# Regrouping the routed tiles of an attention and mixture-of-experts kernel: 2, 4, 5, 4, 1 for 4, 4, 4, 4, with spread units and late clearing

## What was changed

The groups hold 2, 4, 5, 4 and 1 tiles, with 6, 10, 12, 10 and 4 routed units. A group's units are spread evenly over the free places until the next group is ready, where there are more places than units. Each group's clearing is spread over the slots that end 8 slots ahead of its first tile's scatter, from a tile of zeros of its own, and the wait of the first output tile for all clearing goes.

```diff
-GROUP = (4, 4, 4, 4)
+GROUP = (2, 4, 5, 4, 1)
@@ def schedule():
-    free = 0
+    ready = [4 * LAST[g] + (Z_SCAT + 10) // 4 for g in range(GROUPS)]
+    end = ready[-1] + sum(XUNITS)
+    first = 0
     for g in range(GROUPS):
-        m = max(free, 4 * LAST[g] + (Z_SCAT + 10) // 4)
-        for i in range(XUNITS[g]):
-            while m in at:
-                m += 1
-            at[m] = ("X", g, i)
-            m += 1
-        free = m
+        first = max(first, ready[g])
+        spots = [m for m in range(first, end) if m not in at]
+        room = sum(m < ready[g + 1] for m in spots) if g + 1 < GROUPS else 0
+        n = XUNITS[g]
+        for i in range(n):
+            first = spots[i * room // n if room > n else i]
+            at[first] = ("X", g, i)
+        first += 1
     return at
@@
+FILL_AT = {}
+for g in range(GROUPS):
+    begin = 16 * FIRST[g - 1] + Z_SCAT - 8 if g else 6
+    room = 16 * FIRST[g] + Z_SCAT - 8 - begin
+    for r in range(0, ROWS[g], TOK):
+        put(FILL_AT, begin + r * room // ROWS[g], (g, r))
@@
-        zeros = ob[0]
+        zeros = sb("zeros", [P, TOK])
@@ sync engine, each slot z
-                if z >= 6:
-                    for g, r in fills[FILLS * (z - 6):FILLS * (z - 5)]:
-                        fill(g, r)
+                for g, r in FILL_AT.get(z, ()):
+                    fill(g, r)
@@ def f_sq(u):
-                if u == 0:
-                    for g in range(GROUPS):
-                        act.wait_ge(s[f"zfill{g}"], 16 * (ROWS[g] // TOK))
```

More of the change, by code:

```diff
@@ L272, in build @@
             "params_in rest_in br_in w_in0 w_in1 w_row0 w_row1 x_in0 x_in1 x_in2 x_in3 x_in4 x_in5 x_in6 x_in7 x_in8 "
-            "out_done0 out_done1 zsrc zfill0 zfill1 zfill2 zfill3 const pool_set setup_t setup_ev set_d set_a set_p toep_e toep_m toep_d "
+            "out_done0 out_done1 zsrc zfill0 zfill1 zfill2 zfill3 zfill4 const pool_set setup_t setup_ev set_d set_a set_p toep_e toep_m toep_d "
             "wmix wa_ev late_t late_ev late_lo r_sub br_zero br_n br_hi "
@@ L328, in build @@
         N_PARAMS = 16 * (2 + 8 + 2 + 1)
-        FILLS = 2
         block = ctx.enter_context(nc.Block())
@@ L373, in w_bias @@
                   .then_inc(s[f"w_row{i % 2}"], 16)
-            fills = [(g, r) for g in range(GROUPS) for r in range(0, ROWS[g], TOK)]
             def fill(g, r):
```

## The computation

```python
x = x + ln(attn(ln(x), ...))
def moe(xf):                                       # xf = ln(x), [8192, 128]
    shared = gelu(xf @ Wfc_s + bfc_s) @ Wproj_s + bproj_s        # hidden 512
    probs = softmax(xf @ Wr); p, i = top_k(probs, 2); p = p / sum(p)
    gate = zeros([N, 8]).at[arange(N)[:, None], i].add(p)
    routed = 0
    for e in range(8):
        h = gelu(xf @ Wfc[e] + bfc[e]) @ Wproj[e] + bproj[e]
        routed = routed + h * gate[:, e:e + 1]
    return shared + routed
out = x + ln(moe(ln(x)))
```

## The kernel as it stood

| | us |
|---|---|
| median of 3 runs | 980.37 (978.08 to 981.25) |
| profiled execution | 977.32, span 975.5 |
| TensorE busy | 758.9 (78%) |
| VectorE busy | 588.1 (60%) |
| GpSimd busy | 528.8 (54%) |
| ScalarE busy | 421.1 (43%) |

### One profiled run, no edit

How to read it: one execution, slowest core, us unless ns; L and a number is a source line. 1 busy time by engine, 2 the same in 40 slices (tenths; PEclk the granted TensorE clock), 3 DMA queues, 4 the chain that set the end, 5 groups by cost and what they waited for, 6 DMA issues and landing times.

```text
span 975.5 us, 20015 instructions
## 1 busy us (share of the span) xinstructions
PE 758.9 (78%) x5900; PEld 589.5 (60%) x5900; DVE 588.1 (60%) x1757; ACT 421.1 (43%) x1043; POOL 528.8 (54%) x594
## 2 busy tenths in 40 slices
PE   1457567787879999998999999879998995998400
PEld 1234354554648787876778787747776884877300
DVE  3376796997887565669847595977585331121022
ACT  3635655434254545454544545353634542443111
POOL 4356455646456353437384757476756476461273
PEclk9987797896889999999999999998998997999855
DMA  6988969412022222302141414042514334253231
GB/s 190 298 288 284 287 248 339 129 34 55 20 58 71 61 64 58 77 24 68 41 121 33 119 45 108 25 108 48 118 41 113 82 105 125 72 141 105 67 89 45
DMA packets 168058, 107.36 MB, mean 110 GB/s; under 512 B 91779, under 2 KB 142091, under 8 KB 167958
## 3 DMA queue, kind: packets, MB, share of 16 engines
q1 hardware_dynamic: 159766, 89.29, 32.0%
q0 software_dynamic: 8192, 16.79, 6.5%
HBM read 24.22 MB, written 62.91 MB: 89 GB/s over the span
## 4 chain that ended last, share of the span: by engine, by line
PE 39%; DVE 18%; SPq 18%; issue 10%; DMA 5%; POOL 5%; ACT 4%; POOLq 0%; DVEq 0%; ACTq 0%
PE bank L1211 37%; SPq L415 9%; POOL yg L604 3%; DMA xTt<-xhl 3%; DVE prod L895 2%; SPq L429 2%; DVE y L905 2%; SPq L394 2%; SPq L378 2%; DVE gtm L930 2%; DMA yg<-in_L_ffn_bfc 1%; DVE dl L983 1%; DVE gsq L927 1%; SPq L385 1%; DVE xha L864 1%
## 5 line engine op out<-in xcount | busy, mean ns | idle before, releaser
L1211 PE MATMUL bank<-wexp,hid 128*128 (+1 forms) x1792 | 262.2, 290 | 0.0
L1211 PEld LDWEIGHTS bank<-wexp,hid 128*128 128x128 f32 x1792 | 219.3, 193 | 15.4
L725 ACT ACTIVATE hid<-bank 128x512 f32<-128x512 f32 x224 | 131.7, 595 | 177.1 <-PE bank L1211 172.2
L1211 PE MATMUL bank<-kv,toep 128*128 128x256 f32 x512 | 144.0, 408 | 30.3 <-DVE prod L895 12.1
L604 POOL DMA_INDIRECT yg<-rows,slots x128 | 125.2, 978 | 60.0 <-issue 36.2
L1211 PE MATMUL bank<-xX,wexp 128*128 128x128 f16 x1920 | 138.5, 221 | 14.5 <-DMA xX<-rows 11.3
L563 POOL TENSOR_TENSOR kv<-rkv 128x512 f32<-128x512 f32 x128 | 135.8, 1075 | 20.3 <-PE bank L1211 20.1
L587 POOL DMA_INDIRECT rows<-xhl,slots x128 | 126.2, 986 | 37.6 <-issue 36.8
L1211 PEld LDWEIGHTS bank<-xX,wexp 128*128 x1920 | 123.9, 99 | 20.9 <-issue 16.6
L1211 PEld LDWEIGHTS bank<-kv,toep 128*128 128x128 f32 x512 | 94.1, 201 | 49.1 <-issue 27.1
L895 DVE TENSOR_TENSOR prod<-bank,rkv 128x512 f32<-128x512 f32 x128 | 87.2, 681 | 26.9 <-PE bank L1211 26.7
(11 more groups left out here) (183 smaller groups left out, 1078.5 us busy)
## 6 DMA issues: line engine op xcount, KB each, us to landing
rows<-ob SPq DMA_DIRECT2D x136, 256.0 KB, 3.9
rows<-yw SPq DMA_DIRECT2D x160, 64.0 KB
shared<-yw SPq DMA_DIRECT2D x64, 64.0 KB
acc<-shared SPq DMA_DIRECT2D x16, 256.0 KB
out<-ob SPq DMA_DIRECT2D x16, 256.0 KB, 2.4
xres<-in_L_attn_x SPq DMA_DIRECT2D x7, 512.0 KB, 7.2
xX<-rows SPq DMA_TRANSPOSE x160
yg<-in_L_ffn_Wfc SPq DMA_DIRECT2D x8, 256.0 KB, 2.7
```

The costliest lines, as they stand in the source:

```text
L725: act.activation(hid[:, n % 2, j, :], bkF[j % 2][:, :], ACT.Gelu_apprx_tanh, scale=FC_DESCALE)\
L1211: return pe.matmul(o, lhsT, rhs, start=start, stop=stop, **k)
```

## A guess before measuring

A chain across engines sets the pace before routed units, TensorE with them, then gather, combine and store end the kernel. Middle, front and tail savings gave 980 - 12 - 8 - 13 = 947 us, range 927 to 965.

## Measured

Change in run time: -2.6%.

The kernel after took 953.05 us (median of 4 runs, 951.84 to 958.9) against 979.82 us: a ratio of 0.9739 with a 95% interval of 0.9712 to 0.9767, faster by 2.6%. The profiled execution took 951.84 us, with a span of 950.1 us for 975.5.

A forecast was written before the change was run, and what follows sets the result against it.

The forecast's parts named there:

- the middle: Third to last shared unit, 13 tiles with 28 routed units for 29: idle TensorE time partly takes them, 12 us saved.
- the front: Before the middle: clearing spreads out, so weight loads and input transposes meet fewer of its transfers; 8 us saved, an estimate.
- the tail: From the last shared unit to the end: 12 us more for units, 25 less after them, net 13 saved.
- every unit costs the average of 2.4 us: Middle: each routed unit costs (46.3 - 39.9)/2.7 us wherever placed, so only 2 us are saved.
- the first bound: Middle: idle TensorE time takes two routed units up to about 41 us a tile, so 21 us are saved.
- 12 us for added units: Tail: last shared unit and 14 routed units behind it take about 138 us for 126, 12 more.
- mostly gathered beside the last group's units: Tail: group of four mostly gathered during the last units; one tile and queue rest remain, 37 us for 62, 25 less.
- The prediction's case for 990 us: Slower, chance 0.04: early tiles stay at clock 0.81 and lengthen to 46 us, nine tiles by 4 us; tail gives nothing back.
- Its other half: Tail, in the case for 990 us: gathers of eight tiles queue there and give nothing back.

## Afterwards

### Why the prediction held, and which steps of it did not

**The cause of the gain.** The main cause is even placing of the routed units over tiles in which TensorE had idle time, with groups that make units ready early enough to fill them. With the new groups and clearing but units back to back the kernel took 992.5 us against 953.1 with even placing, 39 us. Neither part does it alone: the new groups put alone into the old kernel made it 2.1% slower (998.4 us for 976.9), and with late clearing and the old groups even placing brought 978.9 us to 970.0. No run has the new groups and even placing with the early clearing, so what late clearing adds in the new kernel is open. Without routed units a tile is paced by a chain across engines, with TensorE busy 37.6 of 50 us at a granted clock of 0.81; the first nine tiles from the third on take 375.2 us with 16 units spread evenly and 408.7 us with the same 16 packed back to back. Part of that chain is GpSimd: with the units packed TensorE waits 23.4 us in the middle for a product that stands behind scatters and gathers in GpSimd's queue, and 0.5 us with the units spread.

The clock follows the filling: it was 0.86 to 0.90 in the packed form's empty tiles (TensorE busy 35 of 50 us) and 0.94 to 1.00 in the even form (46 to 47), a mix of the levels of 1.2 and 2.4 GHz. The Trainium skill (TensorE: Matmul & The Clock Gate, HAM oscillation) says that waits between bursts of matmuls throttle the array to half clock, so that the next burst starts cold. By that rule feeding the bursts evenly pays twice, once in filled time and once in clock, and these rows agree with it; how many of the 39 us are the clock's, how many the waits', no run separates.

**The prediction as a whole.** It said 947 us, in 927 to 965, faster with a chance of 0.93. Measured were 953.05 us. The total is close by luck: the middle gave 21 us more than forecast, the front 4 less and the tail 25 less, so large misses cancelled.

**The middle, mis-sized.** The prediction had the right choice before it: either idle TensorE time takes two units up to about 41 us a tile, or every unit costs the average of 2.4 us. It took 12 us, between 21 and 2. Measured were 33.3. Tiles with two units took 42.0 us, so the first bound was the true one, and its 21 us does not come out of its own rates: seven tiles at 41, two at 40 and four at 46.3 us make 552 us for the thirteen tiles, where the kernel before took 587.0. The measured 553.7 is near that sum. The total of the kernel before could not have told the two rules apart: 39.9 us for each tile and 2.4 for each of 29 units make 588 us, two tiles at 39.9 and eleven at 46.3 make 589. Its single tiles leaned to the first rule: over tiles without routed units (mean 40.7 us) one unit added 1 us and three added 6. The average cost of a unit is the wrong tool across a kink, the point at which idle time is used up.

**The front, half right.** Late clearing was to give 8 us, an estimate that no row stood behind. The front got 4.1 us shorter in the new kernel and 6.9 us in the old kernel with late clearing alone, but that kernel ended at 978.9 against 976.9 us, no difference: 8.3 us went back in the middle. There delaying the transfers moved time from one stage to the next and removed none. With the new groups and packed units it was worth 6 us, 992.5 for 998.4.

**The tail, wrong in sign.** The prediction gave 12 us for added units and took 25 back because only one tile would remain behind the last unit: 13 gained. The tail grew by 11.9 us. Both terms were mis-sized: the last shared unit and the 14 units behind it were to take 138 us on TensorE and took 154.7, and what remained behind them was to take 37 us and took 45.3. The step that failed is that the group of four would be "mostly gathered beside the last group's units" at no cost to these. In the trace after, GpSimd could start on that group only at 877.4 us, and then had five tiles of eight gathers in a row, 11.6 us each: 72.7 us for 58.2 of the four tiles before. When TensorE ended, at 904.8 us, 20 of the 40 gathers were still to be issued. The last group's units were no cover: on ScalarE a GELU stood behind a Square that waited for gathered rows and left TensorE idle for 11.1 us, so these units crept at the gathers' pace. With half of the gathers of these five tiles left out that wait was 4.7 us and the kernel took 925.2 us, 28 less, which shows that the gathers set the end. The Trainium skill (DMA: Bandwidth & Descriptors, Issuing engine by pattern) lists indirect transfers under GpSimd alone, by which this queue could not be shared with another engine; all 128 gathers stand on GpSimd here, and no run tries another. The Trainium skill (Perfetto Trace Analysis, DMA Instruction — SWDGE (GPSIMD)) also says that a bar of such an instruction ends when its descriptors are made, not when the data has moved. The trace agrees: the bars are 0.95 us with 0.30 us between them, and the last one ends at 935.1 us, while the combine that waits for its rows starts at 936.9.

**The other side.** The prediction's case for 990 us had sparse units leave the clock low while every early tile went up to 46 us. The opposite happened: tiles with one and two units took 40.5 and 42.0 us at 0.94 to 1.00. Its other half, gathers that queue in the tail and give nothing back, did happen: 72.7 us of them for five tiles.

### What to carry to other kernels

Price a piece of filler work by a kinked line, the larger of the chain's pace and the filled engine's work. Check it on single tiles with different amounts of filler, since a stage's total can fit the kink and the average alike. Then spread the filler so that no stretch passes the kink and none stays below. Ask also which waits it covers: the same queue on GpSimd cost TensorE 23.4 us where the filler was missing and 0.5 where it stood. Freeing work earlier without spreading it can cost more than it brings. At the end, count what each engine still has in its own queue behind the last release: a smaller last group gains little while the collecting engine is the limit.

### What the runs showed that was not expected

- The same routed units, back to back or spread, differ by 45.3 us in the middle, with clocks of 0.86 to 1.00 in place of steady 0.94 to 1.00 from 200 to 400 us; the tile prices of the two traces had said 24.
- The new groups alone, with the units back to back, made the kernel 2.1% slower.
- Moving 81 of the 136 clearing writes of 256 KB out of the first 200 us left the total unchanged (ratio 1.001), though the front was 6.9 us shorter.
- A group that could be computed while the one before is gathered was stretched to the gathers' pace, four stores 11 to 12 us apart, where a GELU stands behind a Square on ScalarE.
